# Hybrid attention block on eight cores: three spills a tile, loads by part, truncated parts, half of the masked queries on GpSimd, idle matmuls in the last end

## The chip, the cores and the metric

One Trainium2 chip, 8 cores. Each core runs the same program on its own sequence of 512 tokens. The metric is the device time of the slowest core in microseconds (us). The engines of a core are TensorE (PE), VectorE (DVE), ScalarE (ACT), GpSimd (POOL) and the queue that issues most DMAs (SyncE, SP).

## The reference, cut to what matters

```python
x = L0_attn_a_x                                   # (8, 512, 128) f32, one sequence a core
x = x + deltanet(layernorm(x), ...)               # gated linear attention, 8 heads of 16, 2 decays a head
x = x + layernorm(x) @ sign(weight).T             # "FFN"
x = x + attention(layernorm(x), qkv, proj)        # causal softmax, 16 heads of 8, rotary embedding
x = x + layernorm(x) @ sign(weight).T
# in attention:
q = q * cos + rotate_half(q) * sin                # and k likewise
scores = einsum('bhsd,bhtd->bhst', q, k) / sqrt(8)
probs = softmax(where(causal, scores, -inf))
out = einsum('bhst,bhtd->bhsd', probs, v) @ proj_w.T + proj_b
```

## The kernel before, in words

The 512 tokens are four tiles of 128. The program has these stages, the last four once a tile:

- **front, features, decays, states, outputs**: the gated linear attention. `products(c)` multiplies the keys by the queries masked by head (`qM`, eight copies of the queries, each times a 0/1 column of `headmask`). `by_head(engine, cp, n)` makes four of these copies for a pair of tiles `cp`, 128x256 each; ScalarE makes all sixteen. The second pair overwrites the first and waits until the product of tile 1 has read it (`g_ps` 2).
- **mid(c)**, letters m, o, w, z in the orders for tiles 0 to 3: output projection, layernorm, FFN, layernorm, q/k/v projection, rotation. It is a chain that goes from engine to engine (TensorE product, VectorE sum, ScalarE square, GpSimd root, and so on).
- **Parts.** Float32 precision in bf16 matmuls: the rotated q and k (`qkf`, 128x256 f32) are split into three bf16 parts, `part 0 = bf16(v)`, `rest = v - part 0`, `part 1 = bf16(rest)`, `part 2 = rest - part 1`. For tiles 0 and 3 VectorE makes all (four instructions after `qkf`), for tiles 1 and 2 ScalarE makes parts 0 and 1 and GpSimd the two residues (`residues_aside`, `residue`).
- **Stack.** The parts are laid out as feature by head; the attention wants them by head, with all nine products of parts on the partition axis. SP spills each part to DRAM (`scratch`, one DMA for k and one for q: six a tile, `L510`, `L511`) and loads it back, every row three times: `ks` with three DMAs (one a part, 24 rows of 4 KB, `L516`), `qs` with one (72 rows, 288 KB, `L523`) that waits for all three q spills. `stacked[c]` counts the four.
- **maxima(c)**, letter x: score matmuls (`L1128`, `L1132`), whose row maxima VectorE takes (`L1519`); **maxima_rows**, t, lays them under the queries (`L1142`, ScalarE `L824`); **attn(c)**, a: the scores again, keys by queries (`L1163`), ScalarE exponentials (`L836`), GpSimd's causal mask (`L663`); **values(c)**, v: `L1180`. The first maxima of a tile wait for `stacked[c]`.
- **end(c)**, letter e: divide, project (`L1198`), turn (`L1201`), FFN product (`L1204`), last sum (`L1546`). All twenty steps of the four tiles are on TensorE's queue, the last tile's at its end. In it `xkT` (the turned `xk`, copied from PSUM) is made by ScalarE after the square and the two instructions of the root (`logs`).

The order of work on each engine is written out by hand in four strings (`PE_ORDER`, `ACT_ORDER`, `DVE_ORDER`, `POOL_ORDER`), one letter a step: each letter advances one stage by one step, and an engine takes its steps strictly in that order. Step k on POOL names nothing before the change. `keep_busy`, h, are 24 idle matmuls on zeros (`heat`, 128x512 bf16, `L879`), all in the first third.

Of the kernel before, what the change touches and what calls it, by code (L numbers as in the profile page):

```python
# [94 lines left out]
    "hhbhhhhhhhfhhhfkkhkuhhhhfhhhkhhhkfddfuddyskuyysdysmdmyykmdhmsyosomymoyodmskwoswoyowyywxxzxwxtzwaatwzaxxz"  # L95
    "xxaxxvtzxxzaavvvtazeaxxvxaxeaxexvexaxeaxxvtxxvxaxeaxaxaaatxeavxxaxeaxaxaeaxaxaxeaxxaxtvxaxaaxaxavaaatvva"
    "eaaaeaeaaaevvveeeeee"
)
ACT_ORDER = (
    "nvsskskkskkkkspssupsyskbkymsmsmmmyommooossomowowoywwoowwzwxxzaxwxzzwazwzaazxxaaexxaaeaaeeaaxeaxaaaaxxeaa"  # L100
    "aaaaeaeaaaaxzxaaaaaaaxeaxaaaeaaaaaeeeeee"
)
DVE_ORDER = (
    "ncncccccgcgcgcgkgcgkgggggkuuqqgsusqqysysysmymyqqymssosommymoyymssqqwsoowyywyxxxxzwwzxxzxxxxxxzzzexxexxzx"
    "exxxexxxxxxexxexxxexxxxxxexxxxxxxeeeeeeee"
)
POOL_ORDER = (
    "bnpbbpbsnuussmvmmsmosoososwowowtttzwtwzwazttzaaattaaaettattaaeattattaaaae"
# [20 lines left out]
def hybrid_block(nc, x, weights, vectors, qk_bias, consts, consts_bf, head_rows, rope, scratch, out):  # L129
    with ExitStack() as ctx:  # L130
# [197 lines left out]
        q_spilled = tile_sems("q_spilled")  # L328
        k_spilled = [sem("k_spilled%d" % m) for m in range(PARTS)]
# [120 lines left out]
        q_parts = scratch[:, 0].rearrange("c (d n) (h t) -> c d n h t", n=PARTS, h=HA)  # L450
        k_parts = scratch[:, 1].rearrange("c (n d) (h t) -> c d n h t", n=PARTS, h=HA)
# [9 lines left out]
        def residues_aside(c):  # L461

            return 0 < c < C - 1

        def residue(engine, c, n):

            if n == 0:
                engine.tensor_tensor(roped_qk[:, c % 2, :, 0, :], qkf[:, c, :, :], parts[:, c, 0, :, :],
                                     ALU.subtract).then_inc(res_ready[c], 1)
            else:  # L470
                engine.tensor_tensor(parts[:, c, 2, :, :], roped_qk[:, c % 2, :, 0, :], parts[:, c, 1, :, :],
                                     ALU.subtract).then_inc(part_ready[c], 1)

        def by_head(engine, cp, n):

            engine.wait_ge(qk_ready, 1)
            if cp == 1:
                engine.wait_ge(g_ps, 2)
            for h in range(4 * n, 4 * n + 4):
                tokens = qT[:, cp * 2 * P:(cp + 1) * 2 * P]  # L480
                ins = engine.activation(qM[:, h, :], tokens, ACT.Copy, scale=headmask[:, h:h + 1])  # L481
            if cp == 0 or n == 1:
                ins.then_inc(qm_ready, 1)
# [4 lines left out]
        def _(sp):  # L488
# [16 lines left out]
            for c in range(C):  # L505


                for n in range(PARTS):
                    sp.wait_ge(part_ready[c], n + 1)
                    sp.dma_start(k_parts[c, :, n], parts[:, c, n, 1, :]).then_inc(k_spilled[n], 16)  # L510
                    sp.dma_start(q_parts[c, :, n], parts[:, c, n, 0, :]).then_inc(q_spilled[c], 16)  # L511

                def key_part(m):

                    sp.wait_ge(k_spilled[m], 16 * (c + 1))
# [16 lines left out]
        def _(pool):  # L532
# [57 lines left out]
            def mid(c):  # L590
# [9 lines left out]
                for n in range(2 if residues_aside(c) else 0):  # L600
                    yield
                    pool.wait_ge(part_ready[c], n + 1)
                    residue(pool, c, n)
# [13 lines left out]
            def before_block(_):  # L617
                for cp in range(2):
# [5 lines left out]
                                       .unsqueeze(2).broadcast_to([P, 2, J, P]), ALU.mult).then_inc(qp_ready, 1)  # L624

# [40 lines left out]
            interleave(POOL_ORDER, a=over(causal, *range(C)), v=over(value_bias, 0), u=over(turned_weights, 0), b=over(bias_parts, 0), p=over(before_block, 0), t=over(maxima_rows, *range(C)), n=over(norm, 0), s=over(spreads, 0), **mid_rows(mid), e=over(end, *range(C)))  # L666

        @block.scalar
        def _(act):
# [79 lines left out]
            def features(_):  # L749
# [8 lines left out]
                for n in range(2):  # L758
                    yield
                    by_head(act, 0, n)  # L760
# [3 lines left out]
                for n in range(2):  # L764
                    yield
                    by_head(act, 1, n)
# [18 lines left out]
            def mid(c):  # L785
# [20 lines left out]
                if residues_aside(c):  # L806
                    yield
                    act.wait_ge(made[c], QK_MADE)
                    act.activation(parts[:, c, 0, :, :], qkf[:, c, :, :], ACT.Copy).then_inc(part_ready[c], 1)
                    yield  # L810
                    act.wait_ge(res_ready[c], 1)
                    act.activation(parts[:, c, 1, :, :], roped_qk[:, c % 2, :, 0, :], ACT.Copy).then_inc(part_ready[c], 1)
# [27 lines left out]
            def end(c):  # L840
# [12 lines left out]
                yield  # L853
                act.wait_ge(xkt_ps, c + 1)
                act.activation(xkT[:, c, :], quarter(bank, 2), ACT.Copy).then_inc(xkt_ready, 1)
# [6 lines left out]
        def _(pe):  # L862
# [57 lines left out]
            def products(c):  # L920
# [4 lines left out]
                pe.wait_ge(qm_ready, 2 if c < 2 else 3)  # L925
# [180 lines left out]
            def maxima(c):  # L1106
                m = GROUP[c]
                width = (c + 1) * P
                for f in range(2):
                    for n in range(MAX_GROUPS[c]):  # L1110
                        yield
                        before = maxima_before(c, f) + n
                        if n == 0 and f == 0:

                            pe.wait_ge(stacked[c], (1 + PARTS) * 16)
# [69 lines left out]

            def end(c):
                bank = PV_BANKS[c]
                yield
                pe.wait_ge(ot_ready, c + 1)
# [3 lines left out]
                yield  # L1193
                pe.wait_ge(ctx_ready, c + 1)
                pe.transpose(quarter(bank, 0), ctxt[:, c, :], ident).then_inc(ct_ps, 1)
                yield
                pe.wait_ge(ct_ready, c + 1)
                pe.matmul(quarter(bank, 1), cT[:, c, :], w[:, W_PROJ:W_PROJ + D], start=True, stop=True).then_inc(proj_ps, 1)  # L1198
                yield
                pe.wait_ge(xk_full, c + 1)  # L1200
                pe.transpose(quarter(bank, 2), xk[:, c, :], ident).then_inc(xkt_ps, 1)  # L1201
                yield
                pe.wait_ge(xkt_ready, c + 1)
# [7 lines left out]
        def _(dve):  # L1211
# [254 lines left out]
            def mid(c):  # L1466
# [18 lines left out]
                if c >= 2:  # L1485

                    dve.wait_ge(part_ready[c - 2], PARTS)
# [8 lines left out]
                if not residues_aside(c):  # L1496
                    plain, turn = roped_qk[:, c % 2, :, 0, :], roped_qk[:, c % 2, :, 1, :]
                    dve.tensor_tensor(parts[:, c, 0, :, :], plain, turn, ALU.add).then_inc(part_ready[c], 1)
                    yield
                    dve.wait_ge(made[c], QK_MADE)  # L1500
                    dve.wait_ge(part_ready[c], 1)
                    residue(dve, c, 0)
                    dve.tensor_tensor(parts[:, c, 1, :, :], qkf[:, c, :, :], parts[:, c, 0, :, :],
                                      ALU.subtract).then_inc(part_ready[c], 1)
                    yield
                    dve.wait_ge(res_ready[c], 1)
                    dve.wait_ge(part_ready[c], 2)
# [106 lines left out]
```

## Time and profile before

| | |
|---|---|
| three runs, median (lowest to highest) | 119.97 us (118.73 to 121.97) |
| the profiled execution, its own time | 119.66 us |
| its span on core 1, the slowest | 118.1 us (cores 115.2 to 118.1) |
| PE busy | 99.0 us (84%) |
| ACT busy | 72.6 us (62%) |
| DVE busy | 71.8 us (61%) |
| POOL busy | 44.4 us (38%) |
| PE, share of the chain that ended last | 58% |

The span goes from the first to the last instruction of a core; the time of the execution is 1.56 us longer. Busy shares are means over stages; the stages are read one by one. PEclk is the granted share of TensorE's full clock of 2.4 GHz; 0.50 is 1.2 GHz.

### The profile page before, as it was taken

How to read it: one execution, taken by the hardware profiler on the slowest of the kernel's cores; microseconds unless marked ns; L12 is line 12 of the kernel's file. 1: busy time of each engine (PE TensorE's matmuls, PEld its weight loads, DVE VectorE, ACT ScalarE, POOL GpSimd, SP SyncE). 2: the span in 40 equal slices, each digit the busy share in tenths (PEclk: the TensorE clock that was granted, in tenths of full speed). 3: DMA queues.
4: the chain of work that ended last, by engine and by line, in shares of the span. 5: the costliest groups of instructions: out<-in, count | busy, mean ns of one | idle time of the engine just before them, and what ended most of it. 6: DMA issues, size and time to landing. Idle time of an engine off the chain costs nothing.

```text
span 118.1 us, 3834 instructions; the slowest of 8 cores (115.2 to 118.1 us)
## 1 busy us (share of the span) xinstructions
PE 99.0 (84%) x1195; PEld 66.3 (56%) x1195; DVE 71.8 (61%) x206; ACT 72.6 (62%) x189; POOL 44.4 (38%) x108
## 2 busy tenths in 40 slices
PE   4999949789899699898598879999979999969431
PEld 1556506375657387475366447666646666759220
DVE  4593798996537427851574677798847996110311
ACT  1322597689862635436359666846788989995230
POOL 7700050259632733645323784327032432224000
PEclk9999999999999958999999999999999999999965
DMA  1837998600000000226242124302600000000000
GB/s 38 204 101 169 215 174 162 103 24 0 6 3 6 0 0 14 52 76 136 64 133 75 33 57 126 88 18 62 160 27 6 0 28 6 0 0 6 22 0 22
DMA packets 6815, 7.13 MB, mean 60 GB/s; under 512 B 3851, under 2 KB 5259, under 8 KB 6796
## 3 DMA queue, kind: packets, MB, share of 16 engines
q1 hardware_dynamic: 6506, 6.64, 23.8%
q10 hardware_dynamic: 290, 0.24, 1.0%
q8 instruction: 10, 0.16, 0.6%
q14 instruction: 9, 0.07, 0.2%
HBM read 4.53 MB, written 1.05 MB: 47 GB/s over the span
## 4 chain that ended last, share of the span: by engine, by line
PE 58%; issue 12%; DVE 8%; ACT 7%; DMA 7%; SPq 2%; POOL 2%; DVEq 1%; ACTq 0%; POOLq 0%
PE ps L1180 9%; PE ps L1163 8%; PE ps L1132 6%; PE ps L879 5%; PE ps L1128 5%; DMA qs<-scratch 4%; DMA scratch<-parts 3%; ACT probs_ring L836 2%; PE ps L1091 2%; PE ps L961 2%; PE ps L1093 1%; POOL rstd L582 1%; PE ps L1198 1%; ACT squares L695 1%; PE ps L1204 1%
## 5 line engine op out<-in xcount | busy, mean ns | idle before, releaser
L1519 DVE TENSOR_REDUCE mrow<-ps 128x1 f32<-128x384 f32 (+3 forms) x44 | 26.0, 636 | 7.1 <-PE ps L1132 7.0
L836 ACT ACTIVATE probs_ring<-ps 128x512 f32<-128x512 f32 (+1 forms) x44 | 22.7, 561 | 2.8 <-PE ps L1163 2.6
L1163 PE MATMUL ps<-qs,ks 128*128 128x128 bf16 x160 | 15.0, 219 | 1.9 <-ACT probs_ring L836 1.6
L663 POOL TENSOR_SCALAR_AFFINE_SELECT probs_ring<-probs_ring 128x512 f32<-128x512 f32 x16 | 10.2, 644 | 15.1 <-ACT probs_ring L836 14.9
L1132 PE MATMUL ps<-ks,qs 128*128 128x128 bf16 (+3 forms) x64 | 15.4, 298 | 0.0
L1163 PEld LDWEIGHTS ps<-qs,ks 128*128 128x128 bf16 x160 | 10.7, 97 | 5.9 <-issue 4.9
L1128 PE MATMUL ps<-cbf 128*128 128x128 bf16 (+2 forms) x44 | 10.7, 243 | 2.8 <-DMA qs<-scratch 1.5
L1180 PE MATMUL ps<-probs_ring,va 128*32 128x128 f32 x320 | 11.3, 276 | 0.1
L879 PE MATMUL ps<-heat 128*128 128x512 bf16 x24 | 9.1, 503 | 1.5 <-POOL heat L533 1.5
L824 ACT ACTIVATE qs<-ps 32x512 bf16<-32x512 f32 x16 | 9.0, 586 | 2.0 <-PE ps L1142 1.8
L1180 PEld LDWEIGHTS ps<-probs_ring,va 128*32 128x32 f32 x320 | 8.1, 109 | 1.9 <-issue 1.3
L1128 PEld LDWEIGHTS ps<-cbf 128*128 128x128 bf16 x44 | 4.2, 96 | 6.5 <-issue 5.4
L566 POOL TENSOR_TENSOR spread<-state,cst 128x144 f32<-128x144 f32 x14 | 5.8, 439 | 2.6 <-DVE state L1351 2.6
L582 POOL TENSOR_TENSOR rstd<-lnv,minus_half 128x1 f32<-128x1 f32 x11 | 6.2, 564 | 1.6
L579 POOL TENSOR_SCALAR lnv<-squared 128x1 f32<-128x1 f32 x11 | 2.2, 202 | 12.0 <-ACT squares L695 11.8
L481 ACT ACTIVATE qM<-qT,cst 128x256 f32<-128x256 f32 x16 | 6.7, 495 | 0.0
L1132 PEld LDWEIGHTS ps<-ks,qs 128*128 128x128 bf16 x64 | 5.9, 97 | 0.7
L695 ACT ACTIVATE squares<-x,totals 128x128 f32<-128x128 f32 x8 | 3.2, 399 | 4.7 <-DVE x L1481 4.7
L796 ACT ACTIVATE midT<-ps 128x128 f32<-128x128 f32 x12 | 3.3, 276 | 4.3 <-PE ps L1079 2.4
L1326 DVE TENSOR_TENSOR am<-dec,ps 128x512 f32<-128x512 f32 x8 | 5.1, 682 | 0.8 <-ACT dec L710 0.8
L710 ACT ACTIVATE dec<-ps 128x512 f32<-128x512 f32 x8 | 4.7, 593 | 1.5 <-PE ps L916 1.5
L1546 DVE SCALAR_TENSOR_TENSOR hg<-ps,rstd,xk 128x128 f32<-128x128 f32 x4 | 1.4, 348 | 6.6 <-PE ps L1204 6.5
(207 smaller groups left out, 209.3 us busy)
## 6 DMA issues: line engine op xcount, KB each, us to landing
ks<-scratch SPq DMA_DIRECT2D x12, 96.0 KB
qs<-scratch SPq DMA_DIRECT2D x4, 288.0 KB
qs<-zeros SPq DMA_DIRECT2D x1, 896.0 KB
scratch<-parts SPq DMA_DIRECT2D x24, 32.0 KB, 1.6
cs<-rope SPq DMA_DIRECT2D x2, 256.0 KB
ks<-head_rows SPq DMA_DIRECT2D x1, 512.0 KB
w<-weights SPq DMA_DIRECT2D x1, 384.0 KB, 3.1
ks<-zeros SPq DMA_DIRECT2D x1, 384.0 KB
```

What stands on the lines that cost most here:

```text
L481: ins = engine.activation(qM[:, h, :], tokens, ACT.Copy, scale=headmask[:, h:h + 1])
L566: ins = pool.tensor_tensor(spread[:, n % SLOTS, j, :, :].rearrange("p (g i) e -> p g i e", i=2), state[:, n % PAIRS, j, :].rearrange("p (i ...
L582: pool.tensor_tensor(rstd[:, c, n:n + 1], lnv[:, c, n:n + 1], minus_half[:, :], ALU.pow).then_inc(rstd_ready[c], 1)
L663: pool.affine_select(diagonal, diagonal, [[0, 4], [1, P]], ALU.is_ge, 0.0, base=0, channel_multiplier=-1).then_inc(causal_ready, 1)
L824: act.activation(qs[K_MAX:, c, 4 * g:4 * g + 4, :], maxima_row(c, g // 2).unsqueeze(1).broadcast_to([QUAD, 4, P]), ACT.Copy).then_inc(mt_r ...
L836: act.activation(probs(c, n * m, m), ps[:, score_bank(c, n), 0:m * (c + 1) * P].rearrange("p (m n) -> p m n", m=m), ACT.Exp, scale=SCALE). ...
L879: pe.matmul(ps[:, BK_MID[1], :], heat[:, 0:P], heat[:, :], start=True, stop=True)
L1128: pe.matmul(o[:, :, c * P:], ident_bf, future_qk.unsqueeze(1).broadcast_to([P, m, P]), start=True, stop=False, skip_group_check=True)
L1132: mm = pe.matmul(o[:, i, :].rearrange("p (c k) -> p c k", k=P), qs[:, c, h, :], ks[:, 0:c + 1, h, :], start=False, stop=True, skip_group_c ...
L1163: mm = pe.matmul(o[:, i, kt, :], ks[:, kt, h, :], qs[:, c, h, :], start=(i == 0 and kt == 0), stop=True, skip_group_check=True)
L1180: mm = pe.matmul(ps[q:q + QUAD, bank, (g // 2) * P:(g // 2 + 1) * P], va_columns(kt, g, i), probs(c, 4 * g + i, 1)[:, 0, kt * P:(kt + 1) * P],
L1519: dve.tensor_reduce(mrow[:, c, h:h + m], ps[:, bank, 0:m * width].rearrange("p (m k) -> p m k", m=m), AX.X, ALU.max).then_inc(max_done, 1)
```

## The change

1. **Spills.** k and q of a part go to DRAM in one DMA: three a tile in place of six. In `scratch` each part has 8 rows of its own for k and for q.
2. **Loads by part.** The key load of a part repeats its 8 rows as a block three times (outermost) where it repeated each row three times in place; the query load becomes three DMAs of 24 rows, one a part, each issued right behind the key load of the same part. `stacked[c]` counts six. Row order on the partition axis is changed on both sides alike.
3. **Parts as upper halves.** Parts 0 and 1 are the upper 16 bits of the float32 words (truncation), read through `upper`. `rest` and part 2 are subtracted from these halves directly, so they no longer wait for the bf16 parts. In all four tiles ScalarE copies parts 0 and 1 and VectorE makes `rest` and part 2; `residue` on GpSimd and the extra sum and part 1 on VectorE are gone.
4. **Masked queries.** `by_head(pool, cp, 1)`: GpSimd makes heads 4 to 7 with `tensor_scalar`, ScalarE heads 0 to 3.
5. **Last end.** For tile 3 eleven idle matmuls (1, 4, 2, 2, 2) stand ahead of the waits of its five steps on TensorE, and VectorE copies `xkT`.
6. **Orders.** All four strings are written anew.

```diff
-        q_parts = scratch[:, 0].rearrange("c (d n) (h t) -> c d n h t", n=PARTS, h=HA)
-        k_parts = scratch[:, 1].rearrange("c (n d) (h t) -> c d n h t", n=PARTS, h=HA)
+        by_row = scratch.rearrange("c k (n r) (h t) -> c k n (r h) t", n=PARTS, t=P)
...
+        def upper(ap):
+            return ap.bitcast(BF16).rearrange("p n (t k) -> p n t k", k=2)[:, :, :, 1]
+        def rest(c):
+            return roped_qk[:, c % 2, :, 0, :]
...
             for h in range(4 * n, 4 * n + 4):
                 tokens = qT[:, cp * 2 * P:(cp + 1) * 2 * P]
+                if n == 0:
+                    ins = engine.activation(qM[:, h, :], tokens, ACT.Copy, scale=headmask[:, h:h + 1])
+                else:
+                    ins = engine.tensor_scalar(qM[:, h, :], tokens, headmask[:, h:h + 1], None, ALU.mult)
+            ins.then_inc(qm_ready, 1)
...
                 for n in range(PARTS):
+                    if n < 2:
+                        sp.wait_ge(part_ready[c], n + 1)
+                    else:
+                        sp.wait_ge(res_ready[c], 2)
+                    sp.dma_start(by_row[c, :, n].rearrange("k r t -> r k t"), parts[:, c, n, :, :]).then_inc(spilled[n], 16)
                 def key_part(m):
+                    sp.wait_ge(spilled[m], 16 * (c + 1))
                     sp.dma_start(ks[m:K_USED:PARTS, c, :, :].rearrange("p h t -> p (h t)"),
-                                 k_parts[c, :, m].rearrange("d h t -> d (h t)").unsqueeze(1)
+                                 scratch[c, 1, m * DA:(m + 1) * DA, :].unsqueeze(0)
+                                 .broadcast_to([PARTS, DA, HA * P])).then_inc(stacked[c], 16)
+                def query_part(m):
+                    sp.dma_start(qs[m * PARTS * DA:(m + 1) * PARTS * DA, c, :, :].rearrange("p h t -> p (h t)"),
+                                 scratch[c, 0, m * DA:(m + 1) * DA, :].unsqueeze(1)
                                  .broadcast_to([DA, PARTS, HA * P])).then_inc(stacked[c], 16)
                 for m in range(PARTS):
                     key_part(m)
-                sp.wait_ge(q_spilled[c], PARTS * 16)
-                sp.dma_start(qs[0:K_USED, c, :, :] ...
+                    query_part(m)
...                                                          # ScalarE, in mid(c), all tiles
+                act.activation(parts[:, c, 0, :, :], upper(qkf[:, c, :, :]), ACT.Copy).then_inc(part_ready[c], 1)
+                act.wait_ge(res_ready[c], 1)
+                act.activation(parts[:, c, 1, :, :], upper(rest(c)), ACT.Copy).then_inc(part_ready[c], 1)
...                                                          # VectorE, in mid(c), all tiles
+                dve.tensor_tensor(rest(c), qkf[:, c, :, :], upper(qkf[:, c, :, :]), ALU.subtract).then_inc(res_ready[c], 1)
+                yield
+                dve.wait_ge(res_ready[c], 1)
+                dve.tensor_tensor(parts[:, c, 2, :, :], rest(c), upper(rest(c)), ALU.subtract).then_inc(res_ready[c], 1)
...                                                          # TensorE, in end(c)
+            def warm(c, n):
+                for _ in range(n if c == LAST else 0):
+                    pe.matmul(ps[:, BK_E[0], :], heat[:, 0:P], heat[:, :], start=True, stop=True)
...                                                          # VectorE, in end(c)
+                if c == LAST:
+                    yield
+                    dve.wait_ge(xkt_ps, c + 1)
+                    dve.tensor_copy(xkT[:, c, :], quarter(bank, 2)).then_inc(xkt_ready, 1)
```

Of the new orders, these stretches matter below (k6 and m1 are the sixth k and the first m on their engine):

```
PE   before: d3 d4 y1 s1 k6 u3 y2 y3 s2 d5 y4 s3 m1     after: d3 y1 s1 d4 s2 u3 y2 y3 k6 d5 m1 y4 s3 m2 k7 y5 y6 m3
POOL before: b4 s1 n2 u1 u2 s2 s3 m1 v1 m2 m3           after: k1 p1 b1 b2 n1 b3 b4 u1 s1 v1 u2 k2 n2 s2 s3 m1 m2 p2 m3
ACT  before: k8 b1 k9 y2 m1 s10 m2                      after: b1 k7 m1 y2 m2 s10
DVE  before: m4 m5 y7 m6 o3 y8 y9 m7                    after: m4 m5 m6 y7 o3 y8 m7 y9
```

On POOL k1 and k2 are the masked queries of the two pairs, n2 is `xnb`, s2 and s3 spread the states for the output of tile 1, m1 is `hg`, p2 the queries times decay of the second pair. On PE k6 is the product of tile 1, y6 the across-block output of tile 1. On DVE m6 and m7 are the residues of tile 0.

## Rows read from the trace of the kernel before

Columns of rows 1 and 6 after the stretch and its length: busy us (instructions) of PE, PEld (weight loads), DVE, ACT, POOL, then PEclk, the busy share of the 16 DMA engines, GB/s.

**Rows 1.** Busy time of each engine in stages of the span, core 1

```profile
48.00:57.50 9.50, 7.17 (x91) 5.02 (x89) 5.09 (x17) 4.39 (x16) 5.07 (x12) 1.00 0.40 94
...
97.00:103.00 6.00, 5.94 (x128) 4.72 (x126) 2.51 (x5) 5.62 (x12) 1.24 (x4) 1.00 0.01 3
...
109.50:118.10 8.60, 2.79 (x10) 1.53 (x10) 1.61 (x7) 1.83 (x7) 0.00 (x0) 0.72 0.05 15
```

**Rows 2.** TensorE's waits from 57 us on: us in total, times, longest

```profile
PE ps L1128 <- DMA qs<-scratch: 1.5, 1, 1.5
```

**Rows 3.** Chain that ended last, around the stack of tile 0: start, us, what

```profile
48.29 3.47 DMA scratch<-parts
...
51.82 0.64 SPq L516
52.56 4.40 DMA qs<-scratch
56.96 0.60 issue
```

**Rows 4.** Instructions in order of time, parts of tile 0 (VectorE)

```profile
45.08 0.42 DVE L1494 TENSOR_TENSOR qkf<-roped_qk 128x256 f32<-128x256 f32 x1 [0.48 <-DVE roped_qk L1489]
...
47.58 0.41 DVE L471 TENSOR_TENSOR parts<-roped_qk,parts 128x256 bf16<-128x256 f32 x1
```

**Rows 5.** Instructions on the tile `parts`: ns min/median/max

```profile
L511 SPq DMA_DIRECT2D scratch<-parts x12: 574/600/616, 46.3 to 79.4; - x12
...
L809 ACT ACTIVATE parts<-qkf x2: 417/418/420, 53.3 to 64.2; 128x256 bf16<-128x256 f32 x2
```

**Rows 6.** Stretch of one us at tile 3's loads, columns as in rows 1

```profile
85.00:86.00 1.00, 0.83 (x8) 0.46 (x7) 1.00 (x4) 0.98 (x3) 0.00 (x0) 1.00 0.61 214
```

**Rows 7.** Groups by line: the prices nearest to GpSimd's masked queries

```profile
L663 POOL TENSOR_SCALAR_AFFINE_SELECT probs_ring<-probs_ring 128x512 f32<-128x512 f32 x16 | 10.2, 644 | 15.1 <-ACT probs_ring L836 14.9
...
L579 POOL TENSOR_SCALAR lnv<-squared 128x1 f32<-128x1 f32 x11 | 2.2, 202 | 12.0 <-ACT squares L695 11.8
...
L468 POOL TENSOR_TENSOR roped_qk<-qkf,parts 128x256 f32<-128x256 f32 x2 | 1.3, 669 | 3.2 <-ACT parts L809 3.2
```

**Rows 8.** Instructions in order of time, GpSimd from 28 us

```profile
28.18 1.30 POOL L558 TENSOR_TENSOR xnb<-xn,vec 128x512 f32<-128x512 f32 x1
...
32.00 0.81 POOL L566 TENSOR_TENSOR spread<-state,cst 128x144 f32<-128x144 f32 x2 [0.76 <-DVE state L1351]
33.83 0.46 POOL L593 TENSOR_TENSOR hg<-hres,vec 128x128 f32<-128x128 f32 x1 [1.01 <-DVE hres L1471]
```

**Rows 9.** The same stretch on ScalarE, VectorE and TensorE

```profile
27.98 1.71 ACT L481 ACTIVATE qM<-qT,cst 128x256 f32<-128x256 f32 x4
...
35.04 0.35 DVE L1475 SCALAR_TENSOR_TENSOR x<-hg,rstd,xb 128x128 f32<-128x128 f32 x1 [0.37 <-ACT rstd L703]
...
26.79 1.08 PE L929 MATMUL ps<-qM,kT 128*64 128x512 f32 x4
```

**Rows 10.** Last end of tile 3, all engines in order of time

```profile
109.42 0.49 PE L1204 MATMUL ps<-sgn,xkT 128*128 128x128 f32 x2
...
110.13 0.41 PE L1191 MATMUL ps<-cst,oT 128*128 128x128 f32 x2 [0.23 <-ACT oT L844]
...
111.51 0.30 PE L1195 MATMUL ps<-cst,hres 128*128 128x128 f32 x1 [0.97 <-DVE hres L1535]
...
113.42 0.45 PE L1201 MATMUL ps<-cst,xk 128*128 128x128 f32 x1 [0.63 <-DVE xk L1540]
...
114.45 0.26 ACT L855 ACTIVATE xkT<-ps 128x128 f32<-128x128 f32 x1
...
114.86 0.77 PE L1204 MATMUL ps<-sgn,xkT 128*128 128x128 f32 x2 [0.99 <-ACT xkT L855]
115.80 0.35 DVE L1546 SCALAR_TENSOR_TENSOR hg<-ps,rstd,xk 128x128 f32<-128x128 f32 x1 [2.53 <-PE ps L1204]
```

**Rows 11.** Idle matmuls: three in a row in order of time

```profile
19.75 0.81 PE L879 MATMUL ps<-heat 128*128 128x512 bf16 x3
```

More of the change, by code:

```diff
@@ L327, in hybrid_block @@
         va_ready = tile_sems("va_ready")
-        q_spilled = tile_sems("q_spilled")
-        k_spilled = [sem("k_spilled%d" % m) for m in range(PARTS)]
+        spilled = [sem("spilled%d" % m) for m in range(PARTS)]
         stacked = tile_sems("stacked")
@@ L459, in roots @@
             return 3 * n
[L461 to L472, printed above, removed]
+        def upper(ap):
+            return ap.bitcast(BF16).rearrange("p n (t k) -> p n t k", k=2)[:, :, :, 1]
+        def rest(c):
+            return roped_qk[:, c % 2, :, 0, :]
         def by_head(engine, cp, n):
@@ L599, in mid @@
                 pool.tensor_tensor(xk[:, c, :], x2[:, c, :], vec[:, VEC_PROJ:VEC_PROJ + D], ALU.add).then_inc(xk_ready[c], 1)
[L600 to L603, printed above, removed]
             def maxima_rows(c):
@@ L624, in before_block, with masked_queries @@
                                        .unsqueeze(2).broadcast_to([P, 2, J, P]), ALU.mult).then_inc(qp_ready, 1)
+            def masked_queries(_):
+                for cp in range(2):
+                    yield
+                    by_head(pool, cp, 1)
             def bias_parts(_):
@@ L664, in causal @@
                                        channel_multiplier=-1).then_inc(causal_ready, 1)
-            interleave(POOL_ORDER, a=over(causal, *range(C)), v=over(value_bias, 0), u=over(turned_weights, 0), b=over(bias_parts, 0), p=over(before_block, 0), t=over(maxima_rows, *range(C)), n=over(norm, 0), s=over(spreads, 0), **mid_rows(mid), e=over(end, *range(C)))
+            interleave(POOL_ORDER, k=over(masked_queries, 0), a=over(causal, *range(C)), v=over(value_bias, 0), u=over(turned_weights, 0), b=over(bias_parts, 0), p=over(before_block, 0), t=over(maxima_rows, *range(C)), n=over(norm, 0), s=over(spreads, 0), **mid_rows(mid), e=over(end, *range(C)))
         @block.scalar
@@ L757, in features @@
                     act.activation(eqk[:, n, :], eqk[:, n, :], ACT.Exp, scale=-1.0).then_inc(elu_exp, 1)
-                for n in range(2):
-                    yield
-                    by_head(act, 0, n)
+                yield
+                by_head(act, 0, 0)
                 yield
@@ L763, in features @@
                 act.activation(ktok[:, :, :], token_bank(BK_E[1]), ACT.Copy).then_inc(ktok_ready, 1)
-                for n in range(2):
-                    yield
-                    by_head(act, 1, n)
+                yield
+                by_head(act, 1, 0)
             def before_block(_):
@@ L805, in mid @@
                         square(c, 2, x1)
[L806 to L812, printed above, removed]
+                yield
+                act.wait_ge(made[c], QK_MADE)
+                act.activation(parts[:, c, 0, :, :], upper(qkf[:, c, :, :]), ACT.Copy).then_inc(part_ready[c], 1)
+                yield
+                act.wait_ge(res_ready[c], 1)
+                act.activation(parts[:, c, 1, :, :], upper(rest(c)), ACT.Copy).then_inc(part_ready[c], 1)
                 yield
@@ L1199, in end @@
                 yield
+                warm(c, 2)
                 pe.wait_ge(xk_full, c + 1)
@@ L1495, in mid @@
                                   ALU.add).then_inc(made[c], 1)
[L1496 to L1507, printed above, removed]
-                    residue(dve, c, 1)
+                yield
+                dve.wait_ge(made[c], QK_MADE)
+                dve.tensor_tensor(rest(c), qkf[:, c, :, :], upper(qkf[:, c, :, :]), ALU.subtract).then_inc(res_ready[c], 1)
+                yield
+                dve.wait_ge(res_ready[c], 1)
+                dve.tensor_tensor(parts[:, c, 2, :, :], rest(c), upper(rest(c)), ALU.subtract).then_inc(res_ready[c], 1)
             def maxima(c):
```

47 lines of the change are left out of this document (23 added, 24 removed).

## The prediction

> **What bounds the kernel now.** I read first the busy time by stage [rows 1]: TensorE is busy 5.94 of 6.00 us from 97 on, and two stages with room stand out: 48 to 57.5 (7.17 of 9.50) and the last 8.60 us (2.79). ScalarE is nearly full too from 97 on (5.62 of 6.00). So work that leaves ScalarE, VectorE or GpSimd shortens nothing by itself; what counts is the chains that make TensorE wait. Next the waits of TensorE [rows 2]: one wait of 1.5 us for the query load of tile 0. The chain [rows 3] shows what stands behind it: the rotated keys of tile 0 are ready at 45.50 (45.08 + 0.42 [rows 4]), the third part at 47.99, its key spill is issued at 48.29 and takes 3.47 us, the query load goes out at 52.56 and lands at 56.96; TensorE goes on at 57.56. Last the end of tile 3 [rows 10]: a chain with one instruction at a time.
>
> **The change part by part.** The sum is made against the profiled execution: span 118.1, time 119.66, that is 1.56 around the span. The median of the runs, 119.97, lies 0.31 above it; I put the 0.31 back at the end.
>
> *Parts of tile 0.* Before, VectorE's last residue starts at 47.58 [rows 4], behind three other instructions on parts. Now `rest` needs only `qkf` and can start at 45.6; ScalarE copies part 0 beside it (0.42 [rows 5]), then part 1, and VectorE makes part 2 after two other steps of its own order, by about 47.2 instead of 47.99: 0.8 us earlier. VectorE's count is 8 fewer instructions in tiles 0 and 3 against 4 that come back there and 4 new in tiles 1 and 2: zero. ScalarE gets 4 more of 0.42 (1.7 us), in stages where it has 5 of 9.5 us free [rows 1]; GpSimd loses four of 0.67 [rows 7]. What covers ScalarE's copies in tile 3 is gone if its exponentials are late there; that costs TensorE at most the 0.83 of two copies.
>
> *Spills.* Six issues a tile become three. The spill that starts in DRAM rows of stride costs SP 0.60 [rows 5]; three of these take 1.8 us and the last is issued at once when part 2 is there, so the last spill has left SP by about 48.0 where before a key spill was issued at 48.29 [rows 3] and a query spill of 0.60 behind it, past 49.2: 1.2 to 1.4 us earlier. Each DMA is twice as large; between "as before" and the longest landing seen, 3.47 [rows 3], I take as before, since the bytes are the same.
>
> *Loads by part.* Key and query loads of parts 0 and 1 now go ahead of the wait for part 2. SP issues six loads where it issued four; at 0.64 for a key load and 0.74 from it to the next issue (51.82 to 52.56 [rows 3]) that is 1.5 more on SP, of which 1.3 falls ahead of the landing of the last spill, but the last load is 96 KB and not 288 KB. Tile 0's stack would be complete some 1.5 to 2 us before 56.96, thus at or before the moment TensorE arrives (57.56 - 1.5 = 56.1). The wait of 1.5 goes. What is late next: the chain of tile 2's layernorms, which is not moved by this and whose steps stand in TensorE's queue between the first maxima of tile 0. I take 0.6 of the 1.5 as kept; bounds 0 and 1.4.
>
> *Masked queries.* ScalarE loses 8 of 0.43 (1.71 for four [rows 9]). The first four stand where GpSimd is idle. The second four (k2) wait for the product of tile 1, which moves behind y3, by my count of TensorE's steps from 26.8 [rows 9] to about 29.1, so they start at 30.2. Queued behind them on GpSimd: `xnb` (before at 28.18), the two spreads (before at 32.00 and earlier), `hg` of tile 0 (before at 33.83) [rows 8]. The price of one is not in the trace. One input, no output but SBUF: 202 ns for one element and 644 for 512 [rows 7] make 0.42 for 256; a two-input operation of that size takes 0.67 [rows 7], the other bound. I take 0.42, since it reads one tensor as the 644 does. Then `xnb` ends at 30.2 + 1.7 + 1.3 = 33.2, the spreads at 34.9, `hg` at 35.4 where it ended at 34.29, and the next sum of tile 0, at 35.04 before [rows 9], starts 0.45 late. Against it stand an earlier tile-0 output (TensorE's k6 no longer ahead of y2, y3) and ScalarE's 1.7 us, but both end at the same `xnb` and `hg`. Cost 0.2 on TensorE's queue; bounds -0.7 and +1.2 (0.67 each). On the way to the stack this eats 0.4 of the 1.5 to 2 us.
>
> *Last end.* `xkT` was made at 114.45 to 114.71, behind ScalarE's square and root, though its input was ready at 113.87 (113.42 + 0.45) [rows 10]. On VectorE it can start at 114.0 and end at 114.3: 0.4 us. The root is ScalarE's instruction before the copy, so it ends by about 114.55; the last sum needs it too and would now start at 114.9, so it is not late. The clock in this stage is 0.72 [rows 1], between 1.2 and 2.4 GHz, and the matmuls show it: the FFN product 0.77 against 0.49 for tile 2, where the engine had just been busy [rows 10]. If the idle matmuls keep 2.4 GHz, 0.28 there and some 0.17 in `L1201` come back. One takes 0.215 ((0.81 - 0.38)/2, 0.38 being the first one's own span) [rows 11]; the four ahead of `L1195` take 0.86 in a gap of 0.97 (110.54 to 111.51) [rows 10], the twos 0.43, the last of them in what is left of the gap from 113.87 to 114.86 once `xkT` is early, about 0.5. At 1.2 GHz four would take 1.7 and cost 0.8. I take 0.85 as the gain, bounds 0.2 and 0.95.
>
> Here the Trainium skill ("TensorE: Matmul & The Clock Gate") agrees that TensorE is slowed after idling and kept fast by work; without it the sum keeps the two levels of the rows.
>
> *Orders in the attention.* From 57.5 on the same matmuls run in another order. TensorE's waits there sum to few us and I see no reason for a sign: -0.2, bounds -1.0 and +0.8.
>
> Sum: -0.6 + 0.2 - 0.85 - 0.2 = -1.45, so 118.2 for a run like the profiled one, and 118.5 as the median.
>
> **The rivals.**
>
> *A. The relief is kept whole.* The stack is early, TensorE keeps 1.3 of the 1.5, ScalarE's lighter start moves tile 1 and the new order saves 0.9 of the late waits, GpSimd costs nothing: -1.3 - 0.9 - 0.85 = -3.05, 116.9. For it speaks that TensorE waits on chains in the middle; against it that in-order steps of tile 2 follow at once. Chance 0.28.
>
> *B. The key loads become narrow.* A second of tile 3's loads moves 214 GB/s with 0.61 of 16 DMA engines busy [rows 6], 22 GB/s an engine. The new key load's outermost dimension is the repeat of three. If a load is spread only over as many DMA engines as that, 96 KB take 98.3/(3 x 22) = 1.5 us, not 0.56 on eight; three of them and their share of the queries (1.7 us) put 6.2 us on the same three engines, from about 49.5 on: the stack lands at 56.5 and the wait of 1.5 stays near 1.1. That loses the 0.6: 119.1. For it: nothing in the old loads is so narrow, so no row speaks; the old ones begin with 8 and 24. Chance 0.15. "DMA: Bandwidth & Descriptors" of the Trainium skill (Why a DMA increments its semaphore by 16) has this rule: the number of engines is the largest up to 16 that divides the slowest dimension of both sides, three here.
>
> *C. GpSimd's queue sets the pace (slower).* k2 stands ahead of `xnb`, the spreads and `hg`. Each 0.1 us more on one masked query is 0.4 on tile 0's chain and, through y6, on TensorE. From 0.42 + 1.45/4 = 0.78 us on, nothing is gained; at 1.0 the time is 118.5 + 4 x 0.58 = 120.8; 2% above before is passed at 1.4. Against it: no row of such a size with one input is over 0.64 [rows 7]. Chance 0.12.
>
> **How the numbers follow.** Forecast 118.5 with chance 0.45, its own range 117.4 to 119.6; A 0.28, B 0.15, C 0.12. 2% of 119.97 is 2.4 us, about what a measurement of this kernel can tell from no change: below 117.57 is faster, above 122.37 slower. Faster: 0.25 of A and 0.05 of my case, 0.30. Slower: 0.06, half of C, should its delays also push the later tiles. Within: 0.64. The range 116.3 to 121.0 leaves out the best of A and the worse half of C.
>
> **What the changed profile would show.** The wait of `L1128` for a load from `scratch` at tile 0 is gone or under 0.5 us (B: it is still above 0.8, and DMA share is low while key loads run). The last spill of tile 0 is issued less than 2.4 us after `qkf` ends (before, the last key spill alone was issued 2.8 us after it, 45.50 to 48.29). The masked queries on GpSimd take 0.38 to 0.45 us each; `xnb` ends after 32.5, and `hg` of tile 0 follows the spreads. `xkT` of tile 3 on VectorE starts within 0.3 us of `L1201`'s end, the last `L1204` pair takes 0.5, granted clock in the last stage is above 0.85, and `L1195` does not start later after its input than before. I am wrong if the orders of the attention change TensorE's idle time by over 1 us, in either direction, or if C's price holds.

## The result and the profile after

The change makes the kernel slower: 125.77 us (125.37 to 126.73) against 120.27 us, ratio 1.0527, 95% interval 1.0384 to 1.0669. Some executions fall into a slower state at a lower clock; the medians count all runs and the ratios only the fast ones, so the two can differ by one or two per cent. The profiled execution has a span of 123.8 us on core 4 (120.5 to 123.8 over the cores).

What TensorE waited for is the first view, as in [rows 2]: us in total, number of times, the longest.

```profile
PE ps L1126 <- DMA qs<-scratch: 6.2, 3, 2.3
PE ps L927 <- POOL qM L476: 2.6, 2, 1.9
...
PE ps L979 <- POOL spread L565: 1.1, 1, 1.1
```

The one wait for the loads of tile 0 (1.5 us) is now three, in tiles 0, 1 and 3 (2.20, 2.28 and 1.69 us), 6.2 us in all, and 2.6 us are spent on GpSimd's masked queries, which nobody waited for before. The 1.1 us for `spread` are new too: `spread` stands behind the masked queries on GpSimd. The rows of GpSimd show where the 2.6 us come from (start, duration, operation, and in brackets what it waited for):

```profile
28.67 0.48 POOL L647 COPY wrot<-w 128x128 f32<-128x128 f32 x1
30.44 3.62 POOL L476 TENSOR_SCALAR qM<-qT,cst 128x256 f32<-128x256 f32 x4 [1.29 <-PE ps L927]
34.03 1.28 POOL L557 TENSOR_TENSOR xnb<-xn,vec 128x512 f32<-128x512 f32 x1
35.28 1.58 POOL L565 TENSOR_TENSOR spread<-state,cst 128x144 f32<-128x144 f32 x4
36.83 0.45 POOL L592 TENSOR_TENSOR hg<-hres,vec 128x128 f32<-128x128 f32 x1
```

Four masked queries take 3.62 us, not 1.7. `xnb` ends at 35.3, `hg` of tile 0 at 37.3, 3 us later than before [rows 8]. Yet the rotated keys of tile 0 are ready only 1.5 us later, at 46.99 (45.50 before [rows 4]); the first spill goes out at 47.56 and all three have left SP at 48.98. The first key load goes out at 49.28, 0.25 us earlier than before (49.53), and yet TensorE has to wait for the stack:

```profile
49.28 0.76 SPq L512 DMA_DIRECT2D ks<-scratch  x1
```

```profile
59.12 0.38 PE L1126 MATMUL ps<-cbf 128*128 128x512 bf16 x1 [2.20 <-DMA qs<-scratch]
```

Before, TensorE went on with tile 0 at 57.56 [rows 3].

The rows of the SP queue show the loads of tile 1, and those of the chain where they land:

```profile
55.37 1.91 SPq L507 DMA_DIRECT2D scratch<-parts  x3
58.81 0.72 SPq L512 DMA_DIRECT2D ks<-scratch  x1
59.59 0.68 SPq L518 DMA_DIRECT2D qs<-scratch  x1
...
61.89 0.71 SPq L512 DMA_DIRECT2D ks<-scratch  x1
62.65 0.67 SPq L518 DMA_DIRECT2D qs<-scratch  x1
```

```profile
62.65 5.59 DMA qs<-scratch
68.23 0.24 issue
```

The last load has 96 KB, a third of the old query load, and takes 5.59 us from issue to landing where that took 4.40 [rows 3]. From the first key load's issue to the end it is 9.42 us. What the DMA engines do in that time (columns as in rows 1):

```profile
65.00:66.00 1.00, 0.85 (x6) 0.76 (x6) 0.85 (x2) 0.95 (x3) 0.00 (x0) 1.00 0.19 78
66.00:67.00 1.00, 0.20 (x2) 0.06 (x1) 0.42 (x1) 1.00 (x5) 0.18 (x1) 1.00 0.20 77
```

A share of 0.19 to 0.20 is as much as three of 16 DMA engines busy all the time (0.19 x 16 = 3.0), at 78 GB/s or 26 each, and TensorE is busy for only 0.20 us of the second row. The view gives a mean and not which engines worked, so three engines is a reading of it. Before, a load stretch reached 0.61 and 214 GB/s [rows 6]. The rule of the Trainium skill cited in rival B, "DMA: Bandwidth & Descriptors" (Why a DMA increments its semaphore by 16), takes the largest number up to 16 that divides the slowest dimension of both sides, three here; these rows agree with it.

Two of the three waits also cost afterwards. The matmuls of tile 1 behind the wait of 2.28 us:

```profile
68.60 0.64 PE L1130 MATMUL ps<-ks,qs 128*128 128x256 bf16 x2
...
72.44 0.38 PE L1130 MATMUL ps<-ks,qs 128*128 128x256 bf16 x2
```

```profile
59.00:60.00 1.00, 0.88 (x10) 0.66 (x10) 0.17 (x1) 0.40 (x1) 0.31 (x1) 1.00 0.00 0
69.00:70.00 1.00, 1.00 (x7) 0.84 (x5) 0.66 (x2) 0.00 (x0) 0.00 (x0) 0.50 0.00 0
...
63.00:70.00 7.00, 4.18 (x28) 3.22 (x28) 3.06 (x9) 4.29 (x12) 1.73 (x5) 0.90 0.30 83
70.00:77.00 7.00, 6.61 (x78) 4.73 (x77) 5.00 (x11) 5.07 (x12) 2.94 (x7) 0.86 0.27 84
...
89.00:97.00 8.00, 6.31 (x64) 4.38 (x63) 2.75 (x7) 4.09 (x10) 2.03 (x5) 0.79 0.12 40
```

The granted clock (last but two) is 0.90, 0.86 and 0.79 of 2.4 GHz in the long stretches. At two levels, that is 1.4 + 2.0 = 3.4 us at 1.2 GHz behind the wait of tile 1 and 3.4 us behind that of tile 3 ((1 - 0.90) x 7 / 0.5, and so on), 6.8 us in all, in which up to 3.4 us of matmul time is lost. The wait of tile 0 was as long (2.20 us), and the clock behind it stayed at 1.00, as the first row shows. Nor is all of this loss new. The kernel before ran at 1.2 GHz for 3.4 us between 40 and 50 us (clock 0.83 there), and its last end at 0.72; over the whole span the slowest cores have 0.970 after and 0.966 before.

The last end did what was forecast, to be compared with [rows 10]:

```profile
120.08 0.30 PE L1210 MATMUL ps<-cst,xk 128*128 128x128 f32 x1 [0.20 <-DVE xk L1544]
...
120.49 0.29 DVE L1549 COPY xkT<-ps 128x128 f32<-128x128 f32 x1 [0.56 <-PE ps L1210]
...
120.93 0.46 PE L1214 MATMUL ps<-sgn,xkT 128*128 128x128 f32 x2
...
121.56 0.35 DVE L1554 SCALAR_TENSOR_TENSOR hg<-ps,rstd,xk 128x128 f32<-128x128 f32 x1 [0.78 <-PE ps L1214]
```

From the copy `oT` (116.27, before 109.60) to the end of `hg` it takes 5.64 us where it took 6.55: 0.91 less.

### The profile page after: what moved, and what is told of

It reads as the page before. It is cut to its first block, busy times and chain, and to the rows that moved or that the text cites. A ratio compares the mean times of both kernels' runs of the same rounds, so it can differ in the third digit from the quotient of the medians.

```text
span 123.8 us, 3851 instructions; the slowest of 8 cores (120.5 to 123.8 us)
## 1 busy us (share of the span) xinstructions
PE 102.6 (83%) x1206; PEld 67.7 (55%) x1206; DVE 72.1 (58%) x207; ACT 70.6 (57%) x184; POOL 49.3 (40%) x112
## 4 chain that ended last, share of the span: by engine, by line
PE 45%; DMA 13%; issue 11%; POOL 9%; DVE 8%; SPq 6%; ACT 4%; DVEq 0%; ACTq 0%; POOLq 0%
DMA qs<-scratch 8%; PE ps L1178 7%; PE ps L1161 6%; PE ps L1130 5%; POOL qM L476 4%; PE ps L877 4%; SPq L512 3%; DMA scratch<-parts 3%; PE ps L1126 2%; SPq L518 2%; PE ps L927 2%; DVE mrow L1523 2%; DMA vrow<-vectors 2%; PE ps L1187 2%; PE ps L1089 2%
## 5 line engine op out<-in xcount | busy, mean ns | idle before, releaser
L1126 PE MATMUL ps<-cbf 128*128 128x128 bf16 (+2 forms) x44 | 11.3, 257 | 6.9 <-DMA qs<-scratch 6.2
L1130 PE MATMUL ps<-ks,qs 128*128 128x128 bf16 (+3 forms) x64 | 16.8, 318 | 0.0
L1161 PE MATMUL ps<-qs,ks 128*128 128x128 bf16 x160 | 16.0, 227 | 0.9 <-ACT qs L821 0.3
L1161 PEld LDWEIGHTS ps<-qs,ks 128*128 128x128 bf16 x160 | 11.8, 103 | 5.0 <-issue 3.4
L476 POOL TENSOR_SCALAR qM<-qT,cst 128x256 f32<-128x256 f32 x8 | 7.3, 926 | 13.0 <-DVE qT L1447 11.7
L1178 PE MATMUL ps<-probs_ring,va 128*32 128x128 f32 x320 | 12.0, 287 | 0.2 <-issue 0.2
L927 PE MATMUL ps<-qM,kT 128*64 128x512 f32 x16 | 4.7, 609 | 2.6 <-POOL qM L476 2.6
L877 PEld LDWEIGHTS ps<-heat 128*128 128x128 bf16 x24 | 2.7, 119 | 4.9 <-issue 4.6
```

Source lines behind the costliest of these rows:

```text
L476: ins = engine.tensor_scalar(qM[:, h, :], tokens, headmask[:, h:h + 1], None, ALU.mult)
L877: pe.matmul(ps[:, BK_MID[1], :], heat[:, 0:P], heat[:, :], start=True, stop=True)
L927: mm = pe.matmul(ps[LB * q:LB * q + LB, BK_G, :], kT[:, at:at + LB], qM[:, :, within_pair:within_pair + LB], start=True, stop=True, skip_g ...
L1126: pe.matmul(o[:, :, c * P:], ident_bf, future_qk.unsqueeze(1).broadcast_to([P, m, P]), start=True, stop=False, skip_group_check=True)
L1130: mm = pe.matmul(o[:, i, :].rearrange("p (c k) -> p c k", k=P), qs[:, c, h, :], ks[:, 0:c + 1, h, :], start=False, stop=True, skip_group_c ...
L1161: mm = pe.matmul(o[:, i, kt, :], ks[:, kt, h, :], qs[:, c, h, :], start=(i == 0 and kt == 0), stop=True, skip_group_check=True)
```

## The experiments

Times are medians; the kernel before ran beside each group (119.81, 119.91, 119.64 and 120.07 us). Ratios are to it, with their 95% interval.

| kernel | us | ratio | interval |
|---|---|---|---|
| the change | 125.77 | 1.053 | 1.038 to 1.067 |
| e1 change, masked queries on ScalarE | 127.02 | 1.075 | 1.059 to 1.091 |
| e2 change, spills and loads as before | 121.10 | 1.014 | 1.003 to 1.025 |
| e3 change, one query load | 121.37 | 1.019 | 1.009 to 1.029 |
| e4 both e1 and e2 | 122.94 | 1.032 | 1.019 to 1.044 |
| e5 before, narrow key loads | 125.30 | 1.051 | 1.046 to 1.056 |
| e6 change, six wide loads | 118.90 | 0.995 | 0.992 to 0.998 |
| e7 e2, one product on GpSimd | 118.38 | 0.990 | 0.981 to 0.999 |
| e8 e2, product of tile 1 early | 122.44 | 1.024 | 1.015 to 1.034 |
| e9 e6, one product on GpSimd | 114.71 | 0.963 | 0.958 to 0.968 |
| e10 before, last end | 119.12 | 0.996 | 0.992 to 1.001 |
| e11 e9 without idle matmuls | 115.24 | 0.968 | 0.963 to 0.972 |
| e12 before, three spills, wide loads | 118.15 | 0.990 | 0.985 to 0.995 |

**e1. All masked queries on ScalarE.**

```diff
-                else:
-                    ins = engine.tensor_scalar(qM[:, h, :], tokens, headmask[:, h:h + 1], None, ALU.mult)
...
-                yield
-                by_head(act, 1, 0)
+                for n in range(2):
+                    yield
+                    by_head(act, 1, n)
```

> The changed kernel with all sixteen masked queries on ScalarE again (two more steps on ScalarE, none on GpSimd), all else as changed. Theory 1, two causes (GpSimd's 0.93 us a masked query in front of tile 0's chain, and slower loads from scratch): the wait at tile 0 starts 1.5 to 2 us sooner, the waits for loads stay, 123.5 to 124.5. Theory 2, GpSimd's queue alone: 120 or less. Theory 3, the new orders are the cost: 125 to 126, no change.

127.02 us: slower than the change by 1 us or so (the intervals overlap), not faster. TensorE waited 3.5 us for ScalarE's masked queries where it had waited 2.6 for GpSimd's:

```profile
PE ps L1125 <- DMA qs<-scratch: 5.5, 3, 2.5
PE ps L926 <- ACT qM L473: 3.5, 2, 2.1
PE ps L1068 <- DVE ytmp L1379: 1.6, 1, 1.6
```

So moving them back did not undo the cost. ScalarE's rows show what stands in the way:

```profile
30.52 1.70 ACT L473 ACTIVATE qM<-qT,cst 128x256 f32<-128x256 f32 x4 [1.81 <-PE ps L926]
33.34 0.28 ACT L793 ACTIVATE midT<-ps 128x128 f32<-128x128 f32 x1 [1.12 <-PE ps L1068]
34.44 0.69 ACT L780 ACTIVATE yT<-ps,epsc 128x512 f32<-128x512 f32 x1 [0.82 <-PE ps L958]
35.02 1.69 ACT L473 ACTIVATE qM<-qT,cst 128x256 f32<-128x256 f32 x4
```

The last four masked queries stand in ScalarE's order behind m1 (`midT`) and y2 (`yT`), for which ScalarE idles 1.9 us, and they end at 36.71. TensorE's product takes them at 36.86, having waited since 34.80. Directly behind the first four they would have ended at about 33.9 (an estimate, 32.22 + 1.69), ahead of TensorE, at the price of a later `midT`. No run has this order. So e1 measures the place that the last four were given and not what ScalarE needs for them.

**e2. Spills and loads as before.**

```diff
-                    sp.dma_start(by_row[c, :, n].rearrange("k r t -> r k t"), parts[:, c, n, :, :]).then_inc(spilled[n], 16)
+                    sp.dma_start(k_parts[c, :, n], parts[:, c, n, 1, :]).then_inc(k_spilled[n], 16)
+                    sp.dma_start(q_parts[c, :, n], parts[:, c, n, 0, :]).then_inc(q_spilled[c], 16)
...
-                    query_part(m)
+                sp.wait_ge(q_spilled[c], PARTS * 16)
+                sp.dma_start(qs[0:K_USED, c, :, :].rearrange("p h t -> p (h t)"),
+                             q_parts[c].rearrange("d n h t -> (d n) (h t)").unsqueeze(1)
+                             .broadcast_to([DA * PARTS, PARTS, HA * P])).then_inc(stacked[c], 16)
```

(and the key loads repeat each row in place, as before)

> The changed kernel with spills and loads as before: six spills, three key loads that repeat each row in place, one query load of 72 rows behind them. Masked queries stay on GpSimd. Theory 1: TensorE's waits for loads fall from 6.2 us to 2 at most, 121 to 122.5. Theory 2: loads cost nothing, 125 to 126. Theory 3: 125 to 126.

121.10 us: 4.7 us of the 5.5 are in the spills and loads. TensorE's waits for loads on the slowest core fall from 6.2 to 2.9 us, where 2 at most were expected.

**e3. One query load, key loads as changed.**

```diff
                 for m in range(PARTS):
                     key_part(m)
-                    query_part(m)
+                sp.dma_start(qs[0:K_USED, c, :, :].rearrange("p h t -> p (h t)"),
+                             scratch[c, 0].unsqueeze(1)
+                             .broadcast_to([PARTS * DA, PARTS, HA * P])).then_inc(stacked[c], 16)
```

> The changed kernel with three spills and its key loads (outermost repeat of three), but one query load of 72 rows behind them: four loads a tile, not six. If the outermost repeat makes the key loads slow, the stack is as late as in the changed kernel, 124 to 126. If it is the number of loads on SP's queue (six of 0.77 us each), it is about as good as with loads as before, 121 to 122.5.

121.37 us, as good as e2, which spoke for the number of loads and against their shape. But its trace did not: from the first key load's issue to the last landing tile 2 took 9.04 us (67.80 to 76.84), in e2 6.63 (71.02 to 77.65). e3 had started its loads 3.2 us earlier; 1.4 of that is its shorter spills (1.96 us from the first spill to the first load, 3.35 in e2). So its tile 2 still landed first, and the time did not show the slower loads.

```profile
67.80 0.72 SPq L512
68.61 0.69 SPq L512
69.39 0.68 SPq L512
70.12 6.72 DMA qs<-scratch
```

The time alone could not decide, and e5 and e6 were made for it.

**e4. e1 and e2 together.** Its edits are theirs.

> Masked queries on ScalarE and spills and loads as before; what is left of the change is the truncated parts, the last end and the new orders. Theory 1: 118.5 to 120, at or under the kernel before, with the 0.9 us of the last end in it. Theory 3: still above 123.

122.94 us, between the two bounds. It stands above e2 by 1.8 us as e1 stands above the change by 1.3: the move to ScalarE, with the last four behind m1 and y2 again, costs alike beside either form of loads. TensorE waits 3.5 us for them here too, so e4 says nothing against the rest of the orders; e9 keeps them all.

**e5. The kernel before with narrow key loads.**

```diff
-                                 k_parts[c, :, m].rearrange("d h t -> d (h t)").unsqueeze(1)
-                                 .broadcast_to([DA, PARTS, HA * P])).then_inc(stacked[c], 16)
+                                 k_parts[c, :, m].rearrange("d h t -> d (h t)").unsqueeze(0)
+                                 .broadcast_to([PARTS, DA, HA * P])).then_inc(stacked[c], 16)
```

(and both operands in the row order that goes with it)

> The kernel before with one thing of the change: each key load repeats its 8 rows as a block three times (outermost) and both operands take the row order that goes with it; loads stay three for keys and one for queries, spills six. Theory of narrow loads: the time from the first key load's issue to the query load's landing grows by 2 to 3 us a tile (in the changed kernel with one query load it was 7.7 to 9.0 us against 6.3 to 7.4 with loads as before); TensorE waits at tile 0 for 1.5 + 2 = 3.5 us, 121.5 to 122.5. Rival (the shape of a load's outermost dimension costs nothing, the split of the query load does): 119.5 to 120.5.

125.30 us: the position of one repeated dimension costs the kernel before 5.4 us, far over the 2 expected. The landing of the last load of tile 0 takes 6.24 us from its issue (4.40 before [rows 3]), and TensorE's waits for loads are 4.1 us (1.5 before):

```profile
51.65 6.24 DMA qs<-scratch
73.87 5.73 DMA qs<-scratch
```

```profile
51.00:52.00 1.00, 1.00 (x32) 0.88 (x34) 0.49 (x1) 0.48 (x2) 1.00 (x3) 1.00 0.19 41
...
54.00:55.00 1.00, 1.00 (x12) 0.79 (x12) 0.00 (x0) 0.85 (x4) 0.38 (x3) 1.00 0.79 250
...
56.00:57.00 1.00, 0.00 (x0) 0.00 (x0) 0.72 (x4) 0.49 (x2) 0.05 (x1) 0.92 0.35 93
57.00:58.00 1.00, 0.00 (x0) 0.00 (x0) 0.00 (x0) 0.00 (x0) 0.72 (x2) 0.50 0.31 71
```

The share of 0.19 is there again as the key loads go out, at 41 GB/s; three us later, with the query load under way, it is 0.79. The last row shows the second part of the price: TensorE has had nothing to do since 56 and its clock is down to 0.50 when the load comes. The mean clock of this core is 0.923, before it was 0.966. That is 11 us more at 1.2 GHz (0.077 x 123.5 / 0.5 against 0.034 x 118.1 / 0.5), up to 5.5 us of matmul time, though part of it lies ahead of the loads (0.86 from 20 to 30 us). Beside the 2.6 us of longer waits it is enough for the 5.4.

**e6. Six loads a tile, all wide.**

```diff
-                                 scratch[c, 1, m * DA:(m + 1) * DA, :].unsqueeze(0)
-                                 .broadcast_to([PARTS, DA, HA * P])).then_inc(stacked[c], 16)
+                                 scratch[c, 1, m * DA:(m + 1) * DA, :].unsqueeze(1)
+                                 .broadcast_to([DA, PARTS, HA * P])).then_inc(stacked[c], 16)
...
                 for m in range(PARTS):
                     key_part(m)
-                    query_part(m)
+                for m in range(PARTS):
+                    sp.dma_start(qs[m:K_USED:PARTS, c, :, :].rearrange("p h t -> p (h t)"),
+                                 scratch[c, 0].rearrange("(n d) t -> d n t", n=PARTS)).then_inc(stacked[c], 16)
```

> The changed kernel with three spills and six loads a tile still, but each load's source begins with its dimension of 8: keys repeat each row in place, and the three query loads (24 rows each, after the keys) each take all three parts. Theory of narrow loads: near loads as before, 121 to 122. Rival, the number of loads is what costs (six issues of 0.77 us and their landing): 124.5 to 126. In between means both.

118.90 us: as many spills and loads as the change, and 6.9 us less. The number of loads is not what costs. The key's shape is not the only difference, as the queries also come behind all the keys and each takes all three parts; e5 has the key's shape alone. Tile 3's six land 7.46 us after the first issue (79.20 to 86.66) where the change's took 8.88 (83.50 to 92.38).

```profile
PE ps L923 <- POOL qM L476: 2.6, 2, 1.9
...
PE ps L1122 <- DMA qs<-scratch: 0.9, 2, 0.7
```

**e7. One product on GpSimd**, with spills and loads as in e2.

```diff
-                else:
-                    ins = engine.tensor_scalar(qM[:, h, :], tokens, headmask[:, h:h + 1], None, ALU.mult)
+                elif h == 4 * n:
+                    ins = engine.tensor_tensor(qM[:, h:h + 4, :], tokens.unsqueeze(1).broadcast_to([P, 4, 2 * P]),
+                                               headmask[:, h:h + 4].unsqueeze(2).broadcast_to([P, 4, 2 * P]), ALU.mult)
```

> Spills and loads as before, and GpSimd's four masked queries of 926 ns as one tensor_tensor on 1024 elements with the mask broadcast. By the two-input rows (669 ns for 256, 1300 for 512) it takes 2.3 to 2.6 us instead of 3.65. If GpSimd's price sets the middle of the kernel, 1 us less than with loads as before (121.1): 120. Rival: another wait takes it up, 121.

118.38 us, 2.7 us under e2. The product of all four heads takes 1.89 us, about half of the four instructions:

```profile
28.40 1.89 POOL L478 TENSOR_TENSOR qM<-qT,cst 128x1024 f32<-128x1024 f32 x1 [1.26 <-PE ps L928]
30.25 1.29 POOL L558 TENSOR_TENSOR xnb<-xn,vec 128x512 f32<-128x512 f32 x1
```

**e8. TensorE's product of tile 1 early**, beside e2. In PE's order k6 moves from behind y3 to behind s1.

```diff
-PE: d3 y1 s1 d4 s2 u3 y2 y3 k6 d5 m1
+PE: d3 y1 s1 k6 d4 s2 u3 y2 y3 d5 m1
```

> Spills and loads as before, all else as changed, but TensorE's product of tile 1 (k6) stands behind s1 again, ahead of u3, y2, y3, so that GpSimd's and ScalarE's second masked queries can start some 1.5 us sooner. If the late k6 exposes them to TensorE (it waits 2.5 us for them now), 120 or less. Rival: the product delays tile 0's output by as much, 121.

122.44 us, 1.3 over e2 (the intervals overlap): the rival holds, and nothing is gained. TensorE's wait for GpSimd shrinks from 2.5 to 1.9 us, but a wait of 1.5 us for tile 0's output (`ytmp`) appears. Moving k6 alone does not help; making the masked queries cheaper does (e7).

**e9. Both mends: e6's loads, e7's product.** The best version.

> The changed kernel with both mends: six wide loads (118.9 alone) and GpSimd's masked queries as one tensor_tensor (2.7 us less beside loads as before). If the two costs are apart, 116 to 117; if the stack's landing only takes up what GpSimd gives back, 118.5.

114.71 us, 3.7% under the kernel before and 11.1 us under the change, better than expected: neither gain takes up the other. The mend of the masked queries saves 1.7 us of GpSimd's time for each pair, and 4.2 us of the whole: with e6's waits for them (2.6 us) goes the wait for the spreads behind them (1.1 us). The clock is 0.995 to 1.0 on all cores, and TensorE is busy 89% of the span. Of all waits for loads 0.2 us are left:

```profile
PE ps L1123 <- DMA qs<-scratch: 0.2, 1, 0.2
```

**e10. The last end alone, on the kernel before.** Its edit is the diff's for `end` and `warm`.

> The kernel before with the last end of the change alone: eleven idle matmuls and the copy on VectorE. The prediction's term: -0.85, bounds -0.2 and -0.95, so 119.0 against 119.9.

119.12 us against 119.64, ratio 0.996 with an interval that just includes 1. Its own trace has 5.64 us from the copy `oT` (110.61) to the end of `hg` (116.25), 0.91 less than before, as after the change; the median shows half of it.

**e11. e9 without the idle matmuls.** `warm` issues nothing.

> As e9, without the eleven idle matmuls of the last end; the copy stays on VectorE. If the idle matmuls hold the clock for the last products, 0.3 to 0.5 us more than e9; if they do nothing, the same.

115.24 us, 0.53 over e9; the intervals of the two ratios overlap. The rows show where it comes from:

```profile
110.35 0.29 DVE L1545 COPY xkT<-ps 128x128 f32<-128x128 f32 x1 [0.70 <-PE ps L1206]
...
110.79 0.77 PE L1210 MATMUL ps<-sgn,xkT 128*128 128x128 f32 x2 [0.54 <-DVE xkT L1545]
```

The last product takes 0.77 as before [rows 10]; with the idle matmuls it takes 0.46.

**e12. Three spills and six wide loads alone, on the kernel before.**

> The kernel before with three spills and six wide loads a tile alone (keys repeat each row in place, then three query loads of 24 rows); parts, masked queries, orders and last end as before. Spills leave SP some 1.2 us sooner a tile, and the sources begin with 8 rows. The wait of 1.2 to 1.5 us at tile 0 goes, and TensorE keeps half of it: 118.8 to 119.4 against 119.6. If the six loads cost by their number, 120.5 or more. What is left between this, the last end (0.5) and e9 (4.9) then belongs to the parts, the masked queries and the orders together.

118.15 us against 120.07, 1.9 us less, more than expected. With the last end (0.5) that is 2.4 of the 5 us by which e9 is ahead of before. If gains add, the other 2.5 belong to truncated parts, masked queries and orders together, which no run takes apart.

## Why the prediction was wrong

The forecast was 118.5 us in a range from 116.3 to 121.0; it came to 125.77. Two terms failed, and a third price was not foreseen.

- **Parts of tile 0, spills.** Right as steps: from the rotated keys (46.99) to the third spill leaving SP (48.98) it takes 2.0 us, where before the last key spill alone was issued 2.8 us after them. e12 shows that the spills and loads, in a wide form and on the kernel before, were worth more (1.9 us) than the 0.6 that I took.
- **Loads by part: the step that failed.** I took -0.6 and held that the stack would be complete before 56.1. I had weighed the narrow loads as rival B and priced it at the loss of that 0.6, with chance 0.15. They were narrow, and the price of one key load was near (1.5 us; 98.3 KB at 77 GB/s are 1.3). The start was right as well: I put it at about 49.5, and the first load went out at 49.28. The length was not. I had 6.2 us, and 0.8 more up to the landing at 56.5 for which no row stands; TensorE could go on only at 59.12, and in tile 1 the loads took 9.42 us. TensorE itself came at 56.92 and not at 56.1, and still waited 2.20. Then I counted the price for tile 0 alone, taking the later tiles' margin as safe, and TensorE waited in tiles 1 and 3 too. And I gave no price to TensorE's clock after a wait. With all loads wide 6.9 us come back (e6); narrow key loads alone cost the kernel before 5.4 (e5).
- **"For it: nothing in the old loads is so narrow, so no row speaks."** Absence of such a row was taken as evidence against. It was none: no row could have shown it.
- **Masked queries: mis-sized.** 0.42 us each was taken from one-input instructions, 202 ns for one element and 644 for 512; measured is 0.92. The bound of 0.67 did not hold it either. The mechanism of rival C (k2 ahead of `xnb`, the spreads and `hg`) was right. Its point that above 0.78 nothing is gained was not borne out: e6 pays 0.92 and, with wide loads, is still just under the kernel before (0.992 to 0.998). By my own formula 0.92 would cost 2.0 us; the mend takes 2.7 off in e7 (against e2) and 4.2 in e9 (against e6).
- **What ScalarE loses does not matter**, I wrote in effect. No run tests it: e1 and e4 give the work back to ScalarE, but half of it behind two steps that wait for TensorE, and come out 1 to 2 us slower.
- **Last end: right in mechanism.** 0.85 forecast, 0.91 in the trace, 0.5 in the medians (e10, e11).
- **Orders in the attention:** -0.2 was a guess. Nothing speaks for a loss there: e9 keeps all orders.
- **Luck.** e6, the change with wide loads, comes to 118.90, close to the forecast. That is no proof of the sum: it still carries the dear masked queries, and e9 without them stands at 114.71, 3.8 us under the forecast. The gains were sized too small as well, and the two errors happen to cancel in e6.

Rivals B and C were each given one of two effects, at 119.1 and 120.8 us; they came together, and my range of up to 121.0 held each alone but not both.

Left open: why one query load behind narrow key loads (e3, 121.4) is so much better than three between them (the change, 125.8), 8.3 us against 9.8 from the first load to TensorE's going on in tile 0, while with wide loads six are fine. The query loads may wait on the three engines behind the key loads; no run separates this. Nor was a version tried with wide key loads and the query loads by part, nor one with all masked queries in a row on ScalarE.

## What to carry to other kernels

Look at the outermost dimension on both sides of every DMA: with a repeat of three placed there the DMA engines worked like three of 16, and moving the repeat inside cost nothing. Price a moved instruction by the same operation with the same kind of operand, and bound it by a measured run of its own when half of it decides the sign. When work is moved between engines to test a cause, its place in the other engine's order is part of the test. And a wait of TensorE of 2 us can cost more than itself, by the slower matmuls behind it.

## What the runs showed of the hardware

- GpSimd's `tensor_scalar` with a column of scalars was dear: eight of 128x256 f32 took 917 to 952 ns each, while one `tensor_tensor` of 128x1024 with the mask broadcast took 1893, half of four. I had expected the one-input form to be the cheaper. Whether the column makes it dear or the operation does, no run separates.
- While loads whose source begins with a repeat of three were under way, the DMA share went down to 0.19: at 78 GB/s after the change (65 to 66 us), at 41 GB/s in e5 (51 to 52 us). With such a repeat in the key loads alone the kernel before took 5.4 us longer.
- TensorE's granted clock fell to 0.50 (1.2 GHz) in a wait of 2.79 us in mid-kernel (e5, 57 to 58 us), and after the change behind waits of 2.28 and 1.69 us, but not behind one of 2.20 (59 to 60 us). In the kernel whose longest wait from 20 us on is 1.0 us (e9) its mean was 0.995 to 1.0 on all eight cores.
